# Prefix states of a linear attention as full 128-row products on a whole and a half-masked copy of the values

## The diff under test

The values with their column of ones (`v1`) are kept twice: copy 0 with rows 64 to 127 of each tile set to zero (ScalarE's copy scaled by the row mask `rm2`), and copy 1 whole. With keys of tile 0 as weights, one product over both copies gives the sums over 64 and over 128 tokens side by side, 272 columns. The sum over 192 tokens is tile 0 with the whole copy plus tile 1 with the half-masked one. Each half of the heads has its own PSUM bank, and VectorE's three masking operations read their state from both banks.

```diff
-                  ("at", [P, NCK, KD, 2, 2, CK]), ("st", [P, NCK - 1, H * DV]), ("v1", [P, TB, H, DV]),
+                  ("at", [P, NCK, KD, 2, 2, CK]), ("st", [P, NCK - 1, H * DV]), ("v1", [P, TB, 2, H, DV]),
...
-            pool.wait_ge(init_pool, 5)
+            pool.wait_ge(init_pool, 9)
+            for tile in range(TB):
+                pool.tensor_copy(tL["v1"][:, tile, 0, :, DH:DV], table("rm2")[:, 0:1].unsqueeze(1).broadcast_to([P, H, 1])) \
+                    .then_inc(init_pool, 1)
...
-                act.activation(t["v1"][:, :, :, 0:DH], src, ACT.Copy)
+                act.activation(t["v1"][:, :, 0, :, 0:DH], src, ACT.Copy, scale=table("rm2")[:, 0:1])
+                act.activation(t["v1"][:, :, 1, :, 0:DH], src, ACT.Copy)
...
-                for c in range(1, NCK):
-                    for half in range(KD):
-                        bank, lo = ((0, 0), (1, 0), (half, H * DV))[c - 1]
-                        lo += half * HH * DV if c < 3 else 0
-                        dst = t["ps"][:, bank, lo:lo + HH * DV]
-                        col = slice(D + half * P, D + (half + 1) * P)
-                        hh = slice(half * HH, half * HH + HH)
-                        full = c // 2
-                        if full:
-                            last = pe.matmul(dst, t["phi"][:, 0, col], t["v1"][:, 0, hh, :], start=True, stop=(c % 2 == 0))
-                        if c % 2:
-                            last = pe.matmul(dst, t["phi"][0:CK, full, col], t["v1"][0:CK, full, hh, :],
-                                             start=(full == 0), stop=True)
+                for half in range(KD):
+                    one = HH * DV
+                    phi = lambda tile: t["phi"][:, tile, D + half * P:D + (half + 1) * P]
+                    v1 = lambda tile: t["v1"][:, tile, :, half * HH:half * HH + HH].rearrange("p f h d -> p f (h d)")
+                    pe.matmul(t["ps"][:, half, 0:2 * one], phi(0), v1(0), start=True, stop=False, skip_group_check=True)
+                    pe.matmul(t["ps"][:, half, 2 * one:3 * one], phi(0), v1(0)[:, 1], start=False, stop=False, skip_group_check=True)
+                    last = pe.matmul(t["ps"][:, half, 2 * one:3 * one], phi(1), v1(1)[:, 0], start=False, stop=True,
+                                     skip_group_check=True)
...
-                diag = table("hm8").unsqueeze(2).broadcast_to([P, 8, DV])
-                for c in (1, 2):
-                    dve.tensor_tensor(t["st"][:, c - 1].rearrange("p (k h d) -> p k h d", k=KD, h=8),
-                                      t["ps"][:, c - 1, 0:H * DV].rearrange("p (k h d) -> p k h d", k=KD, h=8),
-                                      table("hm8").unsqueeze(1).unsqueeze(3).broadcast_to([P, KD, 8, DV]), ALU.mult)
-                last = dve.tensor_tensor(t["st"][:, 2].rearrange("p (k h d) -> p k h d", k=KD, h=8),
-                                         t["ps"][:, :, H * DV:H * DV + HH * DV].rearrange("p k (h d) -> p k h d", h=8),
-                                         table("hm8").unsqueeze(1).unsqueeze(3).broadcast_to([P, KD, 8, DV]), ALU.mult)
+                for c in range(1, NCK):
+                    lo = (c - 1) * HH * DV
+                    last = dve.tensor_tensor(t["st"][:, c - 1].rearrange("p (k h d) -> p k h d", k=KD, h=8),
+                                             t["ps"][:, :, lo:lo + HH * DV].rearrange("p k (h d) -> p k h d", h=8),
+                                             table("hm8").unsqueeze(1).unsqueeze(3).broadcast_to([P, KD, 8, DV]), ALU.mult)
...
-N_POOL = 9 + NCK
+N_POOL = 9 + TB + NCK
```

## The computation

```python
q = _phi(rope(x @ Wq.T)); k = _phi(rope(x @ Wk.T)); v = x @ Wv.T     # 16 heads of 16
def step(carry, qkv):
    K_sum, KV = carry
    q_t, k_t, v_t = qkv
    K_sum = K_sum + k_t
    KV = KV + k_t[..., :, None] * v_t[..., None, :]
    num = jnp.einsum('bhd,bhde->bhe', q_t, KV)
    den = jnp.maximum(jnp.einsum('bhd,bhd->bh', q_t, K_sum), EPS)
    return ((K_sum, KV), num / den[..., None])
```

## The kernel as it stood

| | |
|---|---|
| time, median of 3 runs (lowest to highest) | 2141.34 us (2139.28 to 2143.75) |
| the profiled execution: time, span | 2142.47 us, 2140.7 us |
| granted TensorE clock, mean | 0.868 |
| TensorE matmul busy | 1793.4 us (84%) in 10296 instructions |
| TensorE weight load busy | 1344.0 us (63%) in 10297 instructions |
| VectorE busy | 1032.2 us (48%) |
| ScalarE busy | 785.9 us (37%) |
| GpSimd busy | 587.7 us (27%) |

### Its profile

One profiled execution on the slowest core, in us unless ns is written; L12 is line 12 of the kernel. 1 busy time (PEld: TensorE's weight loads), 2 busy tenths in 40 slices (PEclk: granted clock), 3 DMA queues, 4 the chain that ended last, 5 costly groups with the idle time before them and its releaser, 6 DMA issues. The chain is left out here.

```text
span 2140.7 us, 32938 instructions
## 1 busy us (share of the span) xinstructions
PE 1793.4 (84%) x10296; PEld 1344.0 (63%) x10297; DVE 1032.2 (48%) x2922; ACT 785.9 (37%) x1874; POOL 587.7 (27%) x906
## 2 busy tenths in 40 slices
PE   2778989898898998989989889886642999999995
PEld 2657767686686876867768677664531555555553
DVE  2246646565565655656556666553322223332231
ACT  1233625436254363543634536233110323223331
POOL 2121331423414234142341323312202222222221
PEclk9779969999899998999989999886655999999998
DMA  4101111111101111011110111000007222222224
GB/s 122 19 13 23 21 25 18 24 30 22 29 17 24 33 24 24 17 24 36 21 24 17 25 37 19 15 6 15 16 8 275 40 42 40 41 40 40 42 41 99
DMA packets 187400, 77.18 MB, mean 36 GB/s; under 512 B 151024, under 2 KB 181952, under 8 KB 185568
## 3 DMA queue, kind: packets, MB, share of 16 engines
q1 hardware_dynamic: 163120, 47.91, 9.9%
q0 software_dynamic: 13872, 19.16, 5.2%
q10 hardware_dynamic: 10368, 9.59, 1.7%
HBM read 49.06 MB, written 31.75 MB: 38 GB/s over the span
## 5 line engine op out<-in xcount | busy, mean ns | idle before, releaser
L1362 PE MATMUL gu<-w,hT 128*128 x576 | 268.2, 609 | 31.9 <-ACT hT L1398 30.9
L1362 PEld LDWEIGHTS gu<-w,hT 128*128 128x128 f32 x576 | 104.3, 191 | 153.4 <-issue 153.4
L1489 DVE SCALAR_TENSOR_TENSOR gated<-th,gu 128x512 f32<-128x512 f32 x72 | 49.5, 688 | 275.5 <-ACT th L1408 275.5
L383 POOL TENSOR_TENSOR s_C<-s_C,small_C 128x616 f32<-128x616 f32 x64 | 77.9, 1216 | 374.5 <-DVE small_C L1029 374.5
L735 PE MATMUL ps<-vmain_C,pT_C 128*128 128x34 f32 x1024 | 139.3, 283 | 22.0 <-ACT pT_C L515 21.9
L735 PEld LDWEIGHTS ps<-vmain_C,pT_C 128*128 128x128 f32 x1024 | 134.5, 203 | 33.3 <-ACT pT_C L515 30.3
L218 POOL TENSOR_TENSOR small_C<-tab 128x1 f32<-128x1 f32 x80 | 15.4, 192 | 497.6 <-DVE small_C L952 321.1
L720 PE MATMUL ps<-kbd_C,qT_C 64*128 64x308 f32 x512 | 120.9, 560 | 23.0 <-ACT qT_C L495 16.6
L1373 PEld LDWEIGHTS psY<-w,innerT 128*128 128x128 f32 x576 | 109.4, 190 | 46.1 <-issue 35.0
L1373 PE MATMUL psY<-w,innerT 128*128 x576 | 136.2, 379 | 0.8 <-ACT innerT L1405 0.8
L1328 POOL DMA_INDIRECT sum_scratch<-y,to x72 | 112.1, 1558 | 34.4 <-issue 34.4
(11 more groups left out here) (254 smaller groups left out, 3969.3 us busy)
## 6 DMA issues: line engine op xcount, KB each, us to landing
hin<-sorted_rows ACTq DMA_DIRECT2D x72, 130.0 KB, 2.1
w<-in_w SPq DMA_DIRECT2D x8, 1024.0 KB, 7.4
vw_A<-v_scratch SPq DMA_DIRECT2D x256, 22.0 KB, 2.1
w<-in_proj SPq DMA_DIRECT2D x4, 1024.0 KB, 8.1
x_A<-in_x SPq DMA_DIRECT2D x16, 256.0 KB
v_scratch<-v_A SPq DMA_DIRECT2D x16, 256.0 KB, 2.1
sum_scratch<-x_out_C SPq DMA_DIRECT2D x16, 256.0 KB, 2.2
w<-in_w SPq DMA_DIRECT2D x8, 512.0 KB, 8.5
```

The lines of the kernel that those rows point to most:

```text
L383: pool.tensor_tensor(t["s"][:, u % 2], t["s"][:, u % 2], mx.unsqueeze(2).broadcast_to([P, HH, SC]), ALU.subtract).then_inc(s["shift_p"], 1)
L1362: last = pe.matmul(gu[:, q, g], hT[:, q, k], w13[:, bass.ds(e, 1), k, g * FF:(g + 1) * FF].rearrange("p o n -> p (o n)"), start=(k == 0), ...
```

## Forecast, written ahead of the run

TensorE was taken as the bound: 0.9 us less per state block, 14 us over 16 sequences, 10 to 11 after waits, less 1 us charged for copy and fills. Predicted 2131 us, range 2121 to 2143.

## Timing with the edit

Change in run time: -5.0%.

| | before | after |
|---|---|---|
| time, median (lowest to highest) | 2142.55 us (2139.28 to 2144.94), 4 runs | 2033.34 us (2031.92 to 2036.74), 4 runs |
| ratio, 95% interval | | 0.950 (0.948 to 0.952) |
| span of the profiled execution | 2140.7 us | 2031.1 us |
| TensorE matmul busy | 1793.4 us | 1681.7 us |
| mean granted clock | 0.868 | 0.914 |

The account below looks back on a forecast made before the run.

Parts of the forecast that it names:

- TensorE sets the pace there: Stretch ahead of the state products: TensorE busy 11.85 of 12.00 us, running through the products without an idle gap.
- priced the new block as partly at half clock: State block: first 0.76 us near full clock gives about 3.5 us, all low 4.28; 3.8 taken, 0.9 less.
- the sign of it: State block before the change: granted clock 0.55 over the block and 1.00 before it, TensorE without an idle gap.
- The strongest case against the change: ScalarE's copy delays evictions, 10 us; block stays at low clock, saving only 5; about 2146 us; no separate chance given.
- A gain from fewer, wider products: State block: four instructions with their weight loads removed, leaving four of 272 columns and eight of 136; streamed columns unchanged.
- One instruction of 272 columns: State block: some 0.26 us at full clock and 0.52 at half, from eight of 256 columns taking 1.99 us.
- The cost of changes of row count: Last three pairs of the state block, each behind a 64/128-row change: 0.75 us a pair instead of 0.55.
- a quarter of the saving would be lost to other engines' waits: Whole loop: other engines' waits take back a quarter of 14 us over 16 sequences, leaving 10 to 11 us.
- The charge of 1 us for the added copy: ScalarE, ahead of eight half copies: 0.57 us copy mostly fits 1.05 us idle; 1 us in all, including initial fills.

## Afterwards

### Why the prediction was wrong

The main cause first: products on 64 of the 128 rows inside the state block (the products of keys and values that make one sequence's prefix states) made TensorE's clock fall to its lower level (1.2 instead of 2.4 GHz) in every sequence from the third to the fourteenth, for 10.24 us, of which only the first 4 lie in the block. With all products on 128 rows this stretch is gone. Eight products of the old width, all on 128 rows, took 2030.0 us against 2033.3 for the change itself and 2140 for the kernel before; the same eight on 64 rows, which leave rows out of the sums, took 2121.4 us, with the stretch back in every sequence.

The closest pair of kernels differs in one line, which puts four of the eight products on 64 or on 128 rows, both with the masked copy made: 2141.7 and 2030.0 us. In both, the block of one sequence stands 54.35 us behind the start of the low stretch ahead of it, and TensorE is busy 3.99 of the 5.00 us before. In the first the clock falls 0.26 us into the block, in the second it stays up.

From the traces, over eleven sequences from the third to the fourteenth (period from block start to block start; low clock summed over all stretches; the last column is for the twelve blocks from the third to the fourteenth):

| state block | time, us | period, us | low clock per sequence, us | low stretches that begin at the block |
|---|---|---|---|---|
| before: 64 and 128 rows mixed | 2140.0 to 2142.6 | 88.81 | 20.48 | every block, 10.24 us |
| before, with the masked copy also made | 2141.7 | 88.78 | 20.48 | every block, 10.24 us |
| all products on 64 rows | 2121.4 | 88.49 | 20.49 | every block, 10.24 us or more |
| 64-row products first, then 128 | 2092.7 | 86.00 | 14.89 | every block, 3.4 or 10.24 us |
| only the first two products on 64 rows | 2080.8 | 85.34 | 13.65 | every block, nearly always 3.4 us |
| the change with its products issued twice | 2079.4 | 84.80 | 9.31 | one of twelve, 3.4 us |
| only the two last parts on 64 rows | 2057.1 | 83.23 | 7.45 | two of twelve, 3.4 us, and two just behind the block |
| the change with half its products twice | 2050.9 | 82.93 | 5.91 | four of twelve, 3.4 us |
| the change | 2033.3 | 81.94 | 6.83 | none |
| all on 128 rows, no wide product | 2030.0 | 81.90 | 6.83 | none |

Point by point:

- That TensorE sets the pace there was right: its idle time per sequence was 8.3 us before and 8.6 after, and the period fell by about what its busy time fell, 7 us.
- The step that failed: the forecast took the low clock in the state block as given from outside, and priced the new block as partly at half clock, 3.8 us after 4.67. The low clock was made by the block's own products. The block takes 1.85 us at full clock, 2.8 us less instead of 0.9, and the 6.1 us behind it that also ran at half clock gained as well, together with a shorter low stretch later in the sequence. Low clock per sequence fell from 20.48 to 6.83 us; half of these 13.65 us is 6.8, and the period fell by 6.87. The trace of the kernel before had the sign of it: full clock ahead of the block, 0.55 in it, and TensorE busy without a gap for 2.2 us up to the fall. The forecast asked only whether TensorE was busy there, not what had brought the clock down.
- The strongest case against the change was that the extra copy delays evictions and the block stays at the low clock throughout, for about 2146 us. It took the clock as given in the same way, and neither half of it happened.
- A gain from fewer, wider products was forecast. There is none: twelve instructions with half the weight loads in the wide part take 1.85 us, sixteen of 136 columns take 1.86. One instruction of 272 columns was priced at 0.26 us at full clock and took 0.23: the forecast had divided the time of eight of 256 columns up to the end of the last, and not from start to start.
- The cost of changes of row count was seen rightly and sized roughly: 0.2 us a pair at the low clock in the forecast, 0.17 us a change at full clock measured. The block before has four such changes inside and one at its end, so at full clock they would cost up to 5 x 0.17 = 0.85 us a sequence, 14 of the 109 us; this is an estimate, and no run parts it from the clock's share. The Trainium skill, TensorEngine Tiling (Array Packing), section Key Properties, says that changing the tiling mode drains TensorE. The 0.17 us agree with that if a product on 64 rows counts as another mode than one on 128, which no trace names.
- That a quarter of the saving would be lost to other engines' waits was not so: TensorE's idle time rose by 0.3 us a sequence, against 7.2 us of busy time saved.
- The charge of 1 us for the added copy was not needed: with the copy alone the kernel took 2141.7 us, ratio 1.001 (1.000 to 1.003). ScalarE's idle time ahead of its next eviction shrank from 1.05 to 0.47 us.

The Trainium skill, TensorE: Matmul & The Clock Gate, section Part 1: The HAM clock gate, says that the clock is set by how busy the array has lately been. The low stretch after TensorE's wait of 3.99 us agrees with it. For the one in the state block the busy time of the trace does not tell: it is 3.99 of 5.00 us ahead of a block where the clock falls and ahead of one where it does not, and 10.24 of 10.24 us while the clock is low.

The place of the block counts too. Where the block begins on 128 rows, the clock fell at it only between 0.14 us before its start and 0.06 us after. With half of the changed kernel's products issued twice the loop drifts through that place, and four blocks of twelve were hit, for 3.4 us each. These falls, and those that come up to 0.25 us before the block in some kernels with products on 64 rows, cannot be laid to the block's own products, which had hardly begun or not at all.

What stays open: what part the work ahead of the block has in the falls. The products on 64 rows of the masked attention that stand ahead of it, and TensorE's wait of 0.85 us that ends 1.7 us before the block, are in every kernel here and were not altered, and no run moved the block without altering what it holds. It was not tested either why the later low stretch went from 10.24 to 6.83 us. In the middle of the trace of the kernel before it begins as TensorE's wait of 4.0 us ends; in the kernel after it begins inside that wait, 1.6 us before its end.

### What to carry to other kernels

Where TensorE bounds a kernel, cut its trace where the granted clock changes, and ask of each low stretch what the engine did before: a stretch with no long wait ahead of it may be made by products on part of the rows, and then a zero-filled copy that allows full 128-row products can be worth far more than the time of the products themselves (here 109 us, from a block that took 75 us in all). Test it with the row count alone changed, and compare blocks that stand at the same place of the loop. At full clock one product of 272 columns saved nothing over two of 136.

### What the runs showed of the hardware that was not expected

- With the engine busy 10.24 of 10.24 us, the clock granted was 0.50. With eight products of 136 columns on 64 rows such a stretch began at every block, from 0.23 us before it to 1.01 us into it; with the same eight on 128 rows at none of the twelve blocks from the third sequence to the fourteenth.
- At the same place of the loop, with 3.99 of 5.00 us busy ahead of it in both, the clock fell 0.26 us into a block that began on 64 rows and stayed up in one all on 128.
- With only the two products at the head of the block on 64 rows the clock fell at each of twelve blocks, but at eleven the low stretch lasted 3.4 us instead of 10.24.
- At full clock a float32 instruction of 272 columns took 0.23 us and one of 136 took 0.115, weight load hidden; a change between 64 and 128 rows added 0.17 us.
- Adding 1.84 us of products on 128 rows per sequence cost 46 us where 29 were due: low clock per sequence rose from 6.83 to 9.31 us. Adding 0.92 us cost 18 us, near the 15 due.
